# Output projection of all four batches in float32, with orders remade

**Trace summary.** How to read it: one execution, slowest core, us unless ns; L and a number is a source line. 1 busy time by engine, 2 the same in 40 slices (tenths; PEclk the granted TensorE clock), 3 DMA queues, 4 the chain that set the end, 5 groups by cost and what they waited for, 6 DMA issues and landing times.

```text
span 183.6 us, 4243 instructions; the slowest of 8 cores (183.2 to 183.6 us)
## 1 busy us (share of the span) xinstructions
PE 172.8 (94%) x1608; PEld 161.6 (88%) x1608; DVE 141.0 (77%) x382; ACT 114.8 (63%) x307; POOL 16.9 (9%) x30
## 2 busy tenths in 40 slices
PE   7799999999999999999999999999999999788970
PEld 7699999999999999999999899899989989566740
DVE  1497969445648589797885778689989999998993
ACT  3355756346735864349249679769479868899700
POOL 1000000000000001010000600010220200412122
PEclk9999999999999999999999999999999999999997
DMA  6895000841000000000000000000010000000012
GB/s 141 274 277 171 0 0 5 182 132 32 2 0 4 0 0 4 0 0 4 0 0 4 0 2 4 2 4 29 0 32 0 2 4 0 0 5 29 24 36 88
DMA packets 4820, 6.83 MB, mean 37 GB/s; under 512 B 576, under 2 KB 3392, under 8 KB 4800
## 3 DMA queue, kind: packets, MB, share of 16 engines
q1 hardware_dynamic: 4384, 6.04, 11.2%
q10 hardware_dynamic: 416, 0.52, 1.5%
HBM read 5.51 MB, written 1.05 MB: 36 GB/s over the span
## 4 chain that ended last, share of the span: by engine, by line
PE 86%; DMA 4%; DVE 4%; issue 2%; ACT 1%; POOL 1%; POOLq 0%; SPq 0%; DVEq 0%
PE gate_bank L410 64%; PE gate_bank L611 6%; PE gate_bank L636 4%; PE gate_bank L600 4%; DMA stage<-adjT 4%; PE gate_bank L527 3%; PE gate_bank L658 1%; PE gate_bank L545 1%; DVE r_tanh L1009 1%; PE gate_bank L620 1%; POOL rstd L1113 1%; ACT r_tanh L784 1%; DVE move L1023 0%; DVE x L1053 0%; ACT adjT_hi L693 0%
## 5 line engine op out<-in xcount | busy, mean ns | idle before, releaser
L410 PE MATMUL gate_bank<-aT_parts,w_hi 128*128 128x256 f32 x288 | 50.6, 284 | 0.0
L410 PEld LDWEIGHTS gate_bank<-aT_parts,w_hi 128*128 128x128 f32 x288 | 40.7, 189 | 0.6 <-ACT r_tanh L707 0.4
L410 PE MATMUL gate_bank<-aT_parts,w_lo 128*128 128x256 f32 x144 | 28.4, 280 | 0.0
L410 PEld LDWEIGHTS gate_bank<-aT_parts,w_lo 128*128 128x128 f32 x144 | 21.9, 188 | 0.0
L784 ACT ACTIVATE r_tanh<-r_tanh,stat 128x256 f32<-128x256 f32 x32 | 16.1, 505 | 4.9 <-DVE stat L1009 4.7
L707 ACT ACTIVATE r_tanh<-gate_bank,bias_r 128x256 f32<-128x256 f32 x24 | 10.1, 472 | 12.6 <-PE gate_bank L410 12.5
L410 PE MATMUL gate_bank<-rhT_parts,u_hi 128*128 128x256 f32 x96 | 17.4, 283 | 0.0
L784 ACT ACTIVATE z_tanh<-z_tanh,stat 128x256 f32<-128x256 f32 x32 | 15.9, 503 | 0.0
L1009 DVE CUSTOM_DVE_ANT_0 r_tanh<-gate_bank,mask 128x256 f32<-128x256 f32 x32 | 12.4, 417 | 3.7 <-PE gate_bank L600 3.7
L410 PEld LDWEIGHTS gate_bank<-rhT_parts,u_hi 128*128 128x128 f32 x96 | 13.8, 188 | 0.0
L707 ACT ACTIVATE gate_bank<-gate_bank,bias_v 128x256 f32<-128x256 f32 x24 | 9.7, 444 | 6.1 <-PE gate_bank L410 5.8
(11 more groups left out here) (152 smaller groups left out, 452.6 us busy)
## 6 DMA issues: line engine op xcount, KB each, us to landing
out<-x SPq DMA_DIRECT2D x8, 128.0 KB, 2.0
x<-x SPq DMA_DIRECT2D x3, 256.0 KB, 9.6
spare_a<-w4T SPq DMA_DIRECT2D x1, 512.0 KB, 7.4
spare_b<-w3T SPq DMA_DIRECT2D x1, 512.0 KB, 8.7
spare_a<-w5T SPq DMA_DIRECT2D x1, 512.0 KB, 9.5
hT<-xT SPq DMA_DIRECT2D x2, 256.0 KB, 9.5
spare_b<-u3T ACTq DMA_DIRECT2D x1, 256.0 KB, 2.6
x<-x ACTq DMA_DIRECT2D x1, 256.0 KB, 7.3
```

The source lines that it names most:

```text
L410: last = nc.tensor.matmul(psum, left_at(left[l], c), right_at(right[r], c), start=(start and n == 0), stop=(stop and n == wanted[-1]), ski ...
```

**Old kernel.**

| | us |
|---|---|
| time, median of 3 (186.31 to 186.54) | 186.39 |
| the profiled execution: its time | 185.38 |
| its span, first to last instruction, slowest core | 183.6 |
| TensorE busy (matmul) | 172.8 |
| TensorE busy (weight load, beside it) | 161.6 |
| VectorE busy | 141.0 |
| ScalarE busy | 114.8 |
| GpSimd busy | 16.9 |

**Computes.**

```python
def gnn(x, adj, ...):                       # three steps
    h = x
    for _ in range(3):
        a = adj @ h
        av = concatenate([a, a], axis=-1)
        z = sigmoid(av @ w3.T + b3 + h @ u3.T + c3)
        r = sigmoid(av @ w4.T + b4 + h @ u3.T + c3)
        hv = tanh(av @ w5.T + b5 + (r * h) @ u5.T + c5)
        h = (1 - z) * h + z * hv
    return h

def attention(x, adj, ...):                 # 8 heads of 32
    q, k, v = x @ Wq + bq, x @ Wk + bk, x @ Wv + bv
    scores = q @ k.T / sqrt(32) + (1 - adj) * -1e9      # per head
    return softmax(scores) @ v @ Wo + bo

x = layernorm(x + gnn(x, adj, ...))
x = layernorm(x + attention(x, adj, ...))
```

**Patch.** The set of batches with a float32 projection grows from (2, 3) to (0, 1, 2, 3). The items `oT_hi` and `oT_lo` go from the lists, and `v` of batches 0 and 1 adds `bv_rows` in place of a plain copy. The lists of TensorE, ScalarE, VectorE and GpSimd are put in another order; that of the DMA queue stays. The diff also has branches for `TURNED_FIRST`, which is empty, so that no instruction comes from them; they are left out below. Of the lists, their beginnings and the parts around the projections are shown.

```diff
-FULL_PROJECTION = (2, 3)
+FULL_PROJECTION = (0, 1, 2, 3)
 FULL_SCORES = ()
+TURNED_FIRST = ()
...
 TENSOR_ORDER = in_order("""
-    xt:0 warm:3 u:000 warm:1 ul:000 warm:1 a:000 xt:1 al:000 a:001 al:001 r:000 u:001 rl:000 ul:001 r:001 rl:001 z:000 z:001
-    a:100 v:000 w:000 wl:000 a:101 v:001 u:100 al:100 w:001 wl:001 ul:100 t:000 u:010 u:101 al:101 t:001
-    a:010 u:011 al:010 ul:010 a:011 r:010 rl:010 r:100 al:011 z:010 ul:101 ul:011 r:011 rl:011 v:010
-    w:010 wl:010 rl:100 z:011 v:011 w:011 wl:011 t:010 r:101 z:100 a:020 al:020 u:020 ul:020 r:020
-    rl:020 t:011 v:020 rl:101 u:021 a:021 al:021 z:020 w:020 ul:021 wl:020 r:021 rl:021 v:021 t:020
...
-    mix:01 o:00 r:120 o:01 ol:00 ol:01 rl:120 t:111 score:10 z:120 v:120 turn:10 w:120 wl:120 a:121
-    turn:11 al:121 turn:12 u:121 t:120 turn:13 ul:121 r:121 rl:121 tri:10 mix:10 z:121 score:11 x1:20
-    v:121 w:121 wl:121 k:20 turn:14 turn:15 turn:16 t:121 q:20 turn:17 vv:20 tri:11 mix:11 score:20
-    x1:30 o:10 o:11 ol:10 ol:11 q:30 k:30 vv:30 turn:20 turn:21 turn:22 score:30 tri:20 turn:23 mix:20
-    turn:30 turn:31 score:21 turn:32 turn:33 tri:30 mix:30 turn:24 score:31 turn:25 turn:26 turn:27
-    tri:21 turn:34 mix:21 turn:35 o:20 turn:36 ol:20 turn:37 ol:21 tri:31 mix:31 o:30 ol:30 ol:31
+    xt:0 warm:3 u:000 warm:1 ul:000 warm:1 a:000 xt:1 al:000 u:001 a:001 al:001 r:000 ul:001 rl:000 r:001 rl:001 z:000 z:001
+    a:100 v:000 w:000 al:100 wl:000 v:001 u:100 ul:100 w:001 t:000 r:100 wl:001 a:101 a:010 al:010 u:010
+    ul:010 u:101 al:101 rl:100 r:010 ul:101 t:001 rl:010 v:010 v:100 w:010 z:010 u:011 r:101 a:011
+    al:011 wl:010 ul:011 z:100 r:011 rl:011 t:010 w:100 wl:100 v:011 rl:101 u:020 z:011 a:020 al:020
+    ul:020 w:011 t:100 wl:011 z:101 r:020 rl:020 v:020 u:110 t:011 u:021 z:020 ul:110 w:020 a:021 ul:021
+    wl:020 al:021 a:110 al:110 r:021 t:020 rl:021 v:021 z:021 w:021 wl:021 v:101 x1:00 w:101 t:021
+    wl:101 r:110 rl:110 k:00 q:00 x1:10 t:101 vv:00 k:10 q:10 u:111 vv:10 z:110 score:00 a:111 v:110
...
+    rl:120 mix:01 o:00 t:111 ol:00 ol:01 v:120 score:10 w:120 wl:120 z:120 a:121 al:121 turn:10 u:121
+    turn:11 turn:12 turn:13 t:120 ul:121 r:121 rl:121 tri:10 mix:10 z:121 score:11 x1:20 v:121 w:121
+    wl:121 k:20 q:20 t:121 turn:14 turn:15 turn:16 turn:17 vv:20 tri:11 mix:11 score:20 x1:30 o:10 ol:10
+    ol:11 k:30 q:30 vv:30 turn:20 turn:21 turn:22 score:30 turn:23 tri:20 mix:20 turn:30 score:21
+    turn:31 turn:32 turn:33 tri:30 mix:30 turn:24 turn:25 score:31 turn:26 turn:27 tri:21 turn:34 mix:21
+    turn:35 o:20 turn:36 ol:20 turn:37 ol:21 tri:31 mix:31 o:30 ol:30 ol:31
""")
 SCALAR_ORDER = in_order("""
-    x_hi:000 xT_hi:000 hi:adjT x_hi:001 xT_hi:001 a_hi:000 hi:w4 a_hi:001 hi:w3 r_tanh:000 r_tanh:001
-    hi:w5 hi:u5 x_hi:100 rh_hi:000 xT_hi:100 z_tanh:000 x_hi:101 rh_hi:001 xT_hi:101 z_tanh:001 cand:000
-    hT_hi:000 a_hi:100 cand:001 h_hi:000 hT_hi:001 a_hi:101 h_hi:001 a_hi:010 r_tanh:010 a_hi:011 hi:wq
...
-    exp2:16 k_hi:20 exp:17 exp2:17 copy:14 copy:16 q_hi:20 copy:17 spread:11 oT_hi:11 x1T_hi:30 exp:20
-    exp2:20 exp:21 exp2:21 exp:22 q_hi:30 k_hi:30 exp2:22 exp:23 exp2:23 copy:20 copy:22 spread:20
-    exp:30 exp2:30 exp:31 exp2:31 exp:32 exp2:32 copy:30 exp:33 exp2:33 exp:24 exp2:24 copy:32 exp:25
...
+    xT_hi:000 x_hi:000 hi:adjT x_hi:001 xT_hi:001 a_hi:000 hi:w4 a_hi:001 hi:w3 r_tanh:000 x_hi:100
+    r_tanh:001 hi:w5 rh_hi:000 x_hi:101 xT_hi:100 hi:u5 z_tanh:000 z_tanh:001 a_hi:100 cand:000
+    rh_hi:001 h_hi:000 hT_hi:000 cand:001 xT_hi:101 a_hi:010 hT_hi:001 r_tanh:100 r_tanh:010 hi:wq
...
+    exp:16 k_hi:20 exp2:16 exp:17 exp2:17 q_hi:20 copy:14 copy:16 copy:17 spread:11 x1T_hi:30 exp:20
+    exp2:20 exp:21 exp2:21 k_hi:30 exp:22 q_hi:30 exp2:22 exp:23 exp2:23 copy:20 copy:22 exp:30 exp2:30
+    spread:20 exp:31 exp2:31 exp:32 exp2:32 exp:33 copy:30 exp2:33 exp:24 copy:32 exp2:24 exp:25
...
 VECTOR_ORDER = in_order("""
-    make:blank make:power hi:u3 xT_lo:000 lo:u3 x_lo:000 lo:adjT x_lo:001 sum:w4 xT_lo:001 a_lo:000
-    lo:w4 sum:w3 make:bias a_lo:001 lo:w3 sum:w5 xT_full:000 lo:w5 rh:000 x_lo:100 lo:u5 xT_full:001
-    rh_lo:000 keep:000 rh:001 xT_lo:100 rh_lo:001 m:000 h_new:000 keep:001 xT_lo:101 hT_lo:000 x_lo:101
-    m:001 h_new:001 h_lo:000 h_lo:001 a_lo:010 hT_lo:001 a_lo:100 a_lo:011 lo:wq rh:010 rh_lo:010
...
-    q_lo:20 v:20 norm1:121 oT:11 oT_lo:10 mask:20 mask2:20 oT_lo:11 x1T_lo:30 mask:21 mask2:21 y2:10
-    mask:22 mask2:22 stats2:10 mask:23 moments2:10 mask2:23 var2:10 q_lo:30 y2:11 k_lo:30 v:30 rcp:20
-    copy:21 stats2:11 mask:30 mask2:30 mask:31 copy:23 mask2:31 mask:32 mask2:32 moments2:11 var2:11
-    oT:20 mask:33 mask2:33 copy:31 mask:24 mask2:24 rcp:30 mask:25 copy:33 mask2:25 norm2:10 mask:26
...
+    make:blank make:power hi:u3 xT_lo:000 lo:u3 xT_full:000 x_lo:000 lo:adjT x_lo:001 sum:w4 xT_lo:001
+    a_lo:000 lo:w4 sum:w3 make:bias a_lo:001 lo:w3 rh:000 sum:w5 lo:w5 xT_full:001 lo:u5 xT_lo:100
+    x_lo:100 rh_lo:000 keep:000 rh:001 keep:001 m:000 rh_lo:001 h_new:000 h_lo:000 hT_lo:000 m:001
+    xT_lo:101 h_new:001 x_lo:101 a_lo:010 a_lo:100 hT_lo:001 rh:010 rh:100 h_lo:001 keep:010 rh_lo:010
...
+    h_new:121 k_lo:20 y1:121 rcp:11 stats1:121 copy:15 moments1:121 var1:121 q_lo:20 v:20 norm1:121
+    oT:11 mask:20 mask2:20 mask:21 x1T_lo:30 y2:10 y2:11 norm2:01 mask2:21 mask:22 mask2:22 stats2:10
+    mask:23 mask2:23 k_lo:30 stats2:11 q_lo:30 v:30 moments2:10 moments2:11 rcp:20 var2:10 copy:21
+    mask:30 mask2:30 copy:23 mask:31 mask2:31 mask:32 mask2:32 oT:20 mask:33 norm2:10 mask2:33 mask:24
+    mask2:24 copy:31 rcp:30 mask:25 var2:11 copy:33 mask2:25 mask:26 mask2:26 oT:30 mask:27 mask2:27
...
 POOL_ORDER = in_order("""
-    npow:020 npow:021 fan:00 x1_bo:00 x1_bo:10 fan:01 npow2:00 fan:10 npow2:01 npow:120 fan:11 npow:121
-    fan:20 npow2:10 x1_bo:20 fan:30 npow2:11 fan:21 x1_bo:30 fan:31 npow2:20 npow2:21 npow2:30 npow2:31
+    npow:020 x1_bo:00 npow:021 fan:00 fan:01 fan:10 npow:120 npow2:00 x1_bo:20 fan:11 npow:121 npow2:01
+    x1_bo:10 fan:20 npow2:10 fan:30 fan:21 npow2:11 fan:31 x1_bo:30 npow2:20 npow2:21 npow2:30 npow2:31
```

More of the change, by code:

```diff
@@ new lines @@
+    wl:101 r:110 rl:110 k:00 q:00 x1:10 t:101 vv:00 k:10 q:10 u:111 vv:10 z:110 score:00 a:111 v:110
+    al:111 ul:111 turn:00 w:110 turn:01 turn:02 wl:110 turn:03 r:111 rl:111 mix:00 tri:00 t:110 v:111
+    score:01 w:111 a:120 z:111 al:120 turn:04 turn:05 turn:06 u:120 wl:111 turn:07 ul:120 r:120 tri:01
+    rl:120 mix:01 o:00 t:111 ol:00 ol:01 v:120 score:10 w:120 wl:120 z:120 a:121 al:121 turn:10 u:121
+    turn:11 turn:12 turn:13 t:120 ul:121 r:121 rl:121 tri:10 mix:10 z:121 score:11 x1:20 v:121 w:121
@@ L64 @@
     load:u3 load:x0.1
-    x_hi:000 xT_hi:000 hi:adjT x_hi:001 xT_hi:001 a_hi:000 hi:w4 a_hi:001 hi:w3 r_tanh:000 r_tanh:001
-    hi:w5 hi:u5 x_hi:100 rh_hi:000 xT_hi:100 z_tanh:000 x_hi:101 rh_hi:001 xT_hi:101 z_tanh:001 cand:000
-    hT_hi:000 a_hi:100 cand:001 h_hi:000 hT_hi:001 a_hi:101 h_hi:001 a_hi:010 r_tanh:010 a_hi:011 hi:wq
-    rh_hi:010 z_tanh:010 r_tanh:011 hi:wk cand:010 rh_hi:011 r_tanh:100 hT_hi:010 z_tanh:011 h_hi:010
-    cand:011 a_hi:020 r_tanh:020 h_hi:011 hT_hi:011 rh_hi:020 hi:wv z_tanh:100 rh_hi:100 a_hi:021
@@ L70 @@
[L70 to L74, removed]
@@ L75 @@
-    copy:07 spread:01 cand:111 oT_hi:01 r_tanh:120 hT_hi:111 h_hi:111 rh_hi:120 exp:10 exp2:10 exp:11
-    z_tanh:120 exp2:11 exp:12 exp2:12 cand:120 exp:13 exp2:13 copy:10 a_hi:121 copy:12 r_tanh:121
-    spread:10 rh_hi:121 z_tanh:121 oT_hi:10 exp:14 x1T_hi:20 exp2:14 exp:15 exp2:15 cand:121 exp:16
-    exp2:16 k_hi:20 exp:17 exp2:17 copy:14 copy:16 q_hi:20 copy:17 spread:11 oT_hi:11 x1T_hi:30 exp:20
-    exp2:20 exp:21 exp2:21 exp:22 q_hi:30 k_hi:30 exp2:22 exp:23 exp2:23 copy:20 copy:22 spread:20
@@ L80 @@
-    exp:30 exp2:30 exp:31 exp2:31 exp:32 exp2:32 copy:30 exp:33 exp2:33 exp:24 exp2:24 copy:32 exp:25
-    spread:30 exp2:25 exp:26 exp2:26 exp:27 exp2:27 copy:24 exp:34 exp2:34 copy:26 exp:35 exp2:35 exp:36
+    xT_hi:000 x_hi:000 hi:adjT x_hi:001 xT_hi:001 a_hi:000 hi:w4 a_hi:001 hi:w3 r_tanh:000 x_hi:100
+    r_tanh:001 hi:w5 rh_hi:000 x_hi:101 xT_hi:100 hi:u5 z_tanh:000 z_tanh:001 a_hi:100 cand:000
+    rh_hi:001 h_hi:000 hT_hi:000 cand:001 xT_hi:101 a_hi:010 hT_hi:001 r_tanh:100 r_tanh:010 hi:wq
@@ new lines @@
+    rh_hi:010 rh_hi:100 a_hi:101 h_hi:001 z_tanh:010 a_hi:011 cand:010 hT_hi:010 h_hi:010 z_tanh:100
+    hi:wk cand:100 r_tanh:011 r_tanh:101 rh_hi:011 hi:wv z_tanh:011 hT_hi:100 a_hi:020 cand:011
+    rh_hi:101 hT_hi:011 z_tanh:101 r_tanh:020 h_hi:011 hi:wo h_hi:100 rh_hi:020 z_tanh:020 cand:020
+    a_hi:021 r_tanh:021 a_hi:110 rh_hi:021 z_tanh:021 cand:021 x1T_hi:00 cand:101 r_tanh:110 k_hi:00
+    x1T_hi:10 q_hi:00 hT_hi:101 h_hi:101 rh_hi:110 k_hi:10 q_hi:10 z_tanh:110 exp:00 exp2:00 exp:01
@@ new lines @@
+    exp2:01 exp:02 a_hi:111 exp2:02 exp:03 copy:00 exp2:03 cand:110 copy:02 r_tanh:111 spread:00
```

(110 more changed lines are left out.)

**Predicted.** TensorE was taken to bound the kernel up to about 155 us, with VectorE, ScalarE and TensorE handing work to one another behind 150 us. 186.4 + 0.6 - 0.5 - 0.3 = 186.2 us, between 185.1 and 187.3.

**Effect.** The kernel now needs 1.2% more time.

The changed kernel takes 188.31 us (median of 6 runs, 188.06 to 188.94) against 186.35 us of the kernel before (185.66 to 187.68). The ratio is 1.0122, with a 95% interval of 1.0093 to 1.0151, so it is slower by about 2.3 us (the two medians differ by 2.0). The forecast was 186.2 us.

A forecast was written before the change was run, and what follows sets the result against it.

The forecast's parts named there:

- the full stretches: TensorE from 14 to 150 us, busy practically without a gap: new orders can't gain there, only open gaps.
- the way to slower: New early order makes TensorE wait for a conversion between 14 and 150 us: 1 us gap, 187.2 us; slower 0.31.
- this term for the lists: Remade orders keep the same work, and take 0.3 us out of TensorE's gaps in the tail.
- The float32 products: Output projection of batches 0 and 1, TensorE: 1.40 us becomes 1.72 each, about 0.6 us added for both.
- VectorE's relief: Conversions and remainders go: about 0.9 us of VectorE at 148 to 150 us, bringing about 0.5 us.
- net for the projection: Output projection of batches 0 and 1: 0.6 us added on TensorE, 0.5 us gained from VectorE.
- The tail by the new lists: Behind 150 us, with more than 2 us of gaps on TensorE, the new orders gain 0.3 us.

**Why the prediction was wrong.**

The forecast was 186.2 us; measured were 188.31 us, 1.2% over the kernel before (1.0093 to 1.0151).

**Main cause: the remade lists put GpSimd's additions of the output bias beside VectorE's layer norm scalings.** The prediction said that in the full stretches the new lists could only open gaps, named a gap of about 1 us as the way to slower, and then counted the lists as a gain of 0.3 us. It looked at the lists of TensorE and at conversions in one engine's queue. The failed step is this term for the lists, with nothing in it for the full stretches: the gaps came there, and not from a conversion but from VectorE being held up by GpSimd. Beside GpSimd's additions of 512 elements per partition at 138.50 and 148.96 us, a scaling of 0.41 us lasted 1.29, and a pair of 0.73 us lasted 1.70. VectorE was busy 12.94 of 13 us there, and TensorE waited 0.58 us at the transposes of the last new h (t:121) and 0.70 us at those of x1 of batch 3 (x1:30), 1.28 us in sum. With only these two additions moved elsewhere in GpSimd's list both waits vanished, and the ratio fell from 1.0122 to 1.0050, about 1.3 us; in the traces, from TensorE's first pass with `rhT_parts` to the end, 161.33 us became 159.91 (medians over the eight cores).

The Trainium skill, on its page "SBUF — State Buffer" in "Who interferes with whom", says that VectorE in its two-port modes (which `tensor_scalar` can enter) and GpSimd share one pair of ports, and that whoever comes first holds it for the whole instruction. The traces agree: the 0.41 us scaling that came 0.17 us behind GpSimd's start ended 0.16 us behind its end, at 1.29 us. A pair of scalings ended 0.47 us behind GpSimd's end both when it started 0.05 us behind GpSimd's start and, in the kernel before with one addition moved there, 0.59 us behind. That the ports are the reason is the page's account; the traces show the lengths alone.

**Second cause: an unused tile.** The prediction has no term for it: everything tied to the empty `TURNED_FIRST` was taken as no instruction, and so as nothing. The tile `ones` of 128 bytes per partition has no instruction either, but it shifts all tiles that are allocated behind it. On the kernel before that one line cost 0.73% (0.47 to 0.98%); with 256 bytes it cost nothing (ratio 0.9996). Within the changed kernel, with the additions already apart, taking it out moved the ratio from 1.0050 to 1.0018. The intervals (1.0026 to 1.0074 and 1.0000 to 1.0035) overlap, but the traces separate them: over the same stretch taking it out made 159.30 us of 159.91, and putting it into the kernel before made 160.07 of 159.04, so 0.61 us in one and 1.03 in the other. Why it costs less with the new lists was not tried, nor was it taken out with the collisions left in. What is left, 0.18% (0.00 to 0.35%) of the time or 0.26 us of the stretch, wasn't taken apart.

**The float32 products: mis-sized, without harm.** The prediction put 0.43 us on each, from the start of a pair to the start of the transposes behind it, and so added 0.6 us for two batches. With the projection alone changed, four of them took 1.58 us in batch 1 where the twelve passes took 1.68: no cost. Of the four the first pair took 0.86 us (from 149.89 to 150.75) and the second 0.72, and the first six passes of batch 0 took 0.81 us in the kernel before. The prediction set a first pair of 0.86 us against a second half of six passes, 0.70 us, so it compared unlike places.

**VectorE's relief: counted as 0.5 us, worth nothing measurable.** The remainders and conversions went, but TensorE's gaps in the tail stayed at 1.3, 0.7 and 0.7 us. The prediction's net for the projection was +0.1 us, and the projection alone on the old lists measured a ratio of 0.9996 (0.9970 to 1.0023). That net is right by luck: two terms of about half a microsecond, both too large, cancelled.

**The tail by the new lists: about right.** From the transposes of x1:30 to the start of the last projection the kernel before took 175.73 - 148.20 = 27.53 us and the changed one 178.46 - 151.19 = 27.27 us (core 0), 0.26 us less, where 0.3 was counted. With the projection alone on the old lists it stayed 27.56 us, so the gain is the lists'. More than that was lost ahead of it.

**What to carry to other kernels.**

Read a reordering engine against engine, not only list by list: for every item of a little used engine that moves, look at what the busy engine does in those microseconds. And read a diff's allocations as part of the change: where matmul passes follow one another without a gap, a shift of the tiles behind one point by 128 bytes was worth more here than the whole change of the projection. Lengths that were measured in one order and one layout hold for these: a scaling of 0.41 us became 1.29 in another order, and a pass grew by 1.2 ns in another layout.

**What the runs showed of the hardware.**

- A tile that no instruction reads or writes, of 128 bytes per partition and allocated behind the weights' tiles and ahead of the activations', set fp32r passes of 256 columns between 14 and 28 us from 117.8 to 119.0 ns apart, on all eight cores and at a granted clock of 1.00, and cost 0.73% (0.47 to 0.98%) of the time. One of 256 bytes left them at 117.8 ns.
- What a collision between GpSimd and VectorE costs depends on when the scaling comes: the same pair of scalings lost 0.97 us when it came 0.05 us behind the start of GpSimd's 1.28 us addition, and 0.43 us when it came 0.59 us behind. Both times it ended 0.47 us behind GpSimd's end. No wait shows in the trace: the instruction is only longer.
- Passes of one shape have no one length, at a granted clock of 1.00: in the kernel before, fp32r passes of 128x256 from `aT_parts` and `w_hi` start 118.4 ns apart between 14 and 50 us and 114.2 ns apart between 136 and 150 us (means over all eight cores, spacings of 90 to 150 ns).
- Four float32 products of 128x256 took 1.58 us where twelve fp32r passes with their weight loads took 1.68 us.
